# Joined router and value products, paired expert masks and a two-step load in a two-layer transformer kernel

## The edit

The router's weights are laid beside the value weights, 4 columns behind each half of 64, so one product of 136 columns makes both. The results of two token tiles share one bank, and two banks are used. The bias is added in two VectorE operations, one for each bank, and the values are copied by ScalarE in four operations, after both additions. The mask of an expert is read from 32 rows of the selection matrix, and its copy in rows 64 to 95 serves the second expert of a pair: masks of experts 1 and 2, and of 3 and 4, are issued one behind the other, ahead of the hidden products; those of 0, 5, 6 and 7 alone. The stores are reordered, so that each of the six carries copies of one part only and the last two carry one copy each. The first group is loaded in four transfers: five terms of each side after the first four stores, the sixth after the last two.

```diff
-K_TERMS = ((1, 5), (2, 3), (3, 0))
+K_TERMS = ((0, 1, 3), (1, 2, 2), (2, 0, 1))
...
-        add(b, "z1", "route1", 1)
+        for pair in range(2):
+            add(b, ("zv", pair), "v1_copied", 4)
         for j in range(4):
             add(b, ("rope", j), "rope", (1, 2, 4, 5)[j])
             if j == 2:
-                add(b, "pick", "route1", 7)
-        add(b, "v1", "v1_copied", 2)
...
                 for m, (part, first, n) in enumerate(Q_TERMS):
-                    parts, at = K_TERMS[m]
+                    kpart, at, copies = K_TERMS[m]
+                    stored = "parts_stored" if m < 2 else "last_parts_stored"
                     if m < 2:
                         sp.wait_ge(sem["rope_cast"], up("rope_cast", 2 * m + 1))
                     else:
                         sp.wait_ge(sem["rope"], up("rope", 9))
                     sp.dma_start(scratch[0, first:first + n].rearrange("m p t -> p m t"),
-                                 pq[:, 0, part:part + 1, :].broadcast_to([P, n, S])).then_inc(sem["q_parts_stored"], 16)
+                                 pq[:, 0, part:part + 1, :].broadcast_to([P, n, S])).then_inc(sem[stored], 16)
                     if m < 2:
                         sp.wait_ge(sem["rope_cast"], up("rope_cast", 2 * m + 2))
                     else:
                         sp.wait_ge(sem["rope"], up("rope", 10))
-                    sp.dma_start(scratch[1, at:at + parts].rearrange("m p t -> p m t"), pq[:, 1, 0:parts, :]).then_inc(sem["k_parts_stored"], 16)
+                    sp.dma_start(scratch[1, at:TERMS:2][0:copies].rearrange("m p t -> p m t"),
+                                 pq[:, 1, kpart:kpart + 1, :].broadcast_to([P, copies, S])).then_inc(sem[stored], 16)
+
+                def load_terms(j, first, last):
+                    sp.dma_start((QS, KS)[j][DH1 * first:DH1 * last, 0, :, :],
+                                 scratch[j, first:last].rearrange("m (d h) t -> (m d) h t", h=H)[:, 0:GH, :])\
+                        .then_inc(sem["parts_loaded0"], 16)
...
                     sp.wait_ge(s_keys, 1)
-                for g in range(LOADED):
+                sp.wait_ge(sem["parts_stored"], up("parts_stored", 64))
+                load_terms(0, 0, TERMS - 1)
+                load_terms(1, 1, TERMS)
+                sp.wait_ge(sem["last_parts_stored"], up("last_parts_stored", 32))
+                load_terms(0, TERMS - 1, TERMS)
+                load_terms(1, 0, 1)
+                for g in range(1, LOADED):
                     load_group(g)
...
-                o = claim("z1")
+                zv = [claim(("zv", pair)) for pair in range(2)]
                 if not more:
-                    unread_products(o, 10)
+                    unread_products(zv[0], 10)
                 pe.wait_ge(sem["x1T_copied"], up("x1T_copied", 1))
                 for t in range(NT):
-                    mm = pe.matmul(o[:, NE * t:NE * (t + 1)], xT[:, P * t:P * (t + 1)], wgate, start=True, stop=True)
-                mm.then_inc(sem["z1_made"], 1)
+                    mm = pe.matmul(zv[t // 2][:, ZV * (t % 2):ZV * (t % 2 + 1)], xT[:, P * t:P * (t + 1)], wzv, start=True, stop=True,
+                                   skip_group_check=True)
+                    if t % 2:
+                        mm.then_inc(sem["zv_made"], 1)
                 pe.wait_ge(sem["splits1"], up("splits1", 2))
                 for j in range(4):
                     o = claim(("rope", j))
                     three(o, [w[:, j, :] for w in qk1], [m[:, :] for m in xTs]).then_inc(sem["rope_in"], 1)
                     if j == 2:
                         turn(claim("pick"), lambda t: picks[:, 3 * 32 * t:3 * 32 * t + P],
-                             lambda t: pe.wait_ge(sem["route1"], up("route1", 6)) if t == 0 else None, BF16).then_inc(sem["pick_turned"], 1)
-                o = claim("v1")
-                for t in range(NT):
-                    mm = pe.matmul(o[:, P * t:P * (t + 1)], xT[:, P * t:P * (t + 1)], wv1, start=True, stop=True)
-                mm.then_inc(sem["v1_made"], 1)
+                             lambda t: pe.wait_ge(sem["route1"], up("route1", 7)) if t == 0 else None, BF16).then_inc(sem["pick_turned"], 1)
                 if more:
                     queries(up_next, claim_next, 0, range(Q_THIRD, HH))
...
-                pe.wait_ge(sem["route1"], up("route1", 8))
+                pe.wait_ge(sem["route1"], up("route1", 9))
+
+                def masks(experts):
+                    for r, e in enumerate(experts):
+                        rows = slice(64 * r, 64 * r + 32)
+                        pe.matmul(claim(("hidden", e)), selw[rows, e, :], gmT[rows, :], start=True, stop=False, skip_group_check=True)
 
                 def hidden(e):
-                    o = claim(("hidden", e))
-                    pe.matmul(o, selw[:, e, :], gmT[:, :], start=True, stop=False, skip_group_check=True)
+                    o = bank(b, ("hidden", e))
                     three(o, [w[:, e, :] for w in w1], [m[:, :] for m in xTs], first=False).then_inc(sem["hidden_made"], 1)
                     if e:
                         down1(e - 1)
 
+                masks([0])
                 hidden(0)
                 if more:
                     rough0(up_next, claim_next, 0)
-                for e in range(1, NE):
-                    if e not in EXPERT_AT.values():
+                dense = [e for e in range(1, NE) if e not in EXPERT_AT.values()]
+                for n in range(0, len(dense), 2):
+                    masks(dense[n:n + 2])
+                    for e in dense[n:n + 2]:
                         hidden(e)
...
-                        pe.wait_ge(sem[parts], up(parts, 32 * (g // LOADED + 1)))
+                        pe.wait_ge(sem[parts], up(parts, 32 * (g // LOADED + (2 if g % LOADED == 0 else 1))))
...
                     if slot in EXPERT_AT:
+                        masks([EXPERT_AT[slot]])
                         hidden(EXPERT_AT[slot])
...
-                scalar.wait_ge(sem["v1_made"], up("v1_made", 1))
-                for k in range(2):
-
-                    scalar.activation(v1g[:, :, :, k, :, VO * k:VO * k + DH1].rearrange("p t g h d -> p (t g) h d"),
-                                      bank(b, "v1").rearrange("p (n k h d) -> p n k h d", k=2, h=GH, d=DH1)[:, :, k, :, :],
-                                      ACT.Copy).then_inc(sem["v1_copied"], 1)
+                scalar.wait_ge(sem["zv_made"], up("zv_made", 2))
+                scalar.wait_ge(sem["route1"], up("route1", 2))
+                for pair in range(2):
+                    for k in range(2):
+                        scalar.activation(v1g[:, 2 * pair:2 * pair + 2, :, k, :, VO * k:VO * k + DH1].rearrange("p t g h d -> p (t g) h d"),
+                                          zv_parts(b, pair)[:, :, 0:P // 2].rearrange("p n (k h d) -> p n k h d", k=2, h=GH)[:, :, k, :, :],
+                                          ACT.Copy).then_inc(sem["v1_copied"], 1)
...
-                dve.wait_ge(sem["z1_made"], up("z1_made", 1))
-                bgw = bg.rearrange("p (o e) -> p o e", o=1).broadcast_to([P, NT, NE])
-                step(up, "route1", dve.tensor_tensor(R[1], bank(b, "z1")[:, 0:NT * NE].rearrange("p (t e) -> p t e", t=NT), bgw, ALU.add))
+                bgw = bg.rearrange("p (o g e) -> p o g e", o=1, g=2).broadcast_to([P, 2, 2, NE // 2])
+                for pair in range(2):
+                    dve.wait_ge(sem["zv_made"], up("zv_made", pair + 1))
+                    dve.tensor_tensor(R[1][:, 2 * pair:2 * pair + 2, :].rearrange("p t (g e) -> p t g e", g=2), zv_parts(b, pair)[:, :, P // 2:ZV // 2].rearrange("p (t g) e -> p t g e", t=2),
+                                      bgw, ALU.add).then_inc(sem["route1"], 1)
+                count["route1"] = 2
+                dve.wait_ge(sem["route1"], up("route1", 2))
...
-                step(up, "route1", dve.tensor_scalar(gm, ohT[0:NE, :], 1.0, -MASKED, ALU.subtract, ALU.mult))
+                step(up, "route1", dve.tensor_scalar(gm, ohT[0:64 + NE, :], 1.0, -MASKED, ALU.subtract, ALU.mult))
...
+    value, router = w[:, 2].reshape(P, P), g["L1_ffn_Wg"]
     out["small"] = np.ascontiguousarray(np.concatenate(
-        [w[:, 2].reshape(P, P), g["L1_attn_w_out"], np.eye(P, dtype=np.float32), g["L0_ffn_Wr"], g["L1_ffn_Wg"],
+        [value[:, 0:P // 2], router[:, 0:NE // 2], value[:, P // 2:P], router[:, NE // 2:NE], g["L1_attn_w_out"],
+         np.eye(P, dtype=np.float32), g["L0_ffn_Wr"],
...
-    out["selw"] = np.repeat(np.concatenate([np.tile(np.eye(NE, dtype=np.float32), (3, 1)), np.zeros((P - 24, NE), np.float32)], 0), P, 1)
+    out["selw"] = np.repeat(np.concatenate([np.tile(np.eye(32, NE, dtype=np.float32), (3, 1)), np.zeros((32, NE), np.float32)], 0), P, 1)
```

More of the change, by code:

```diff
@@ L32 @@
 VO = 16
+ZV = P + NE
 NB = 7
@@ L78 @@
     "stats1": 4, "moments1": 4, "biased1": 1, "scales1": 1, "xn1_ready": 4, "x1T_made": 1, "x1T_copied": 1, "splits1": 2,
```

(34 more changed lines are left out.)

## What the kernel has to compute

```python
x = L0_attn_x
xn = layernorm(x)
x = x + L0_attn(xn) + L0_ffn(xn)        # windowed attention, 8 gated experts
xn = layernorm(x)
# L1 attention: 16 heads of 8, rotary positions, causal
q, k, v = split(xn @ w_qkv, 3)
q, k = rope(q), rope(k)
att = softmax(where(causal_mask, -inf, q @ k.T / sqrt(8)))
a = (att @ v) @ w_out
# L1 experts: one of 8 for each token
idx = argmax(softmax(xn @ Wg + bg))
h = gelu(einsum('th,ehi->tei', xn, W1) + b1)
y = einsum('tei,eih->teh', h, W2) + b2
x = x + a + take(y, idx)
```

## Baseline

| | before |
|---|---|
| median of 3 runs | 1132.27 us (1131.09 to 1133.28) |
| profiled execution | 1132.61 us, span 1130.5 us |
| granted TensorE clock, mean | 0.995 |
| PE busy | 1072.6 us (95%), 14754 matmuls |
| VectorE (DVE) busy | 793.7 us (70%) |
| ScalarE (ACT) busy | 559.3 us (49%) |
| GpSimd (POOL) busy | 245.2 us (22%) |
| chain that ended last | PE 65%, DVE 13%, ACT 4%, DMA 4% |

### One profiled run, no edit

The page is one execution under the profiler, slowest core; times in us unless marked ns, Lnnn a source line. Parts: engine busy times, 40 slices in busy tenths (PEclk is TensorE's granted clock), DMA queues, the critical chain, the costliest instruction groups (busy, mean ns, idle before and its releaser), DMA issues.

```text
span 1130.5 us, 34936 instructions
## 1 busy us (share of the span) xinstructions
PE 1072.6 (95%) x14754; PEld 769.3 (68%) x14754; DVE 793.7 (70%) x1992; ACT 559.3 (49%) x1033; POOL 245.2 (22%) x537
## 2 busy tenths in 40 slices
PE   7899999999999999999999999999999999999998
PEld 6677747786477864778558775678746777477863
DVE  7778776677765776666867678667776678764673
ACT  4535465354643646445473455644466364643335
POOL 3121042111421113220241203401043110411113
PEclk8999999999999999999999999999999999999999
DMA  8000310012000120003100040100410003000220
GB/s 303 22 5 10 91 27 21 4 54 60 14 22 3 62 54 13 22 3 95 22 21 13 2 99 17 32 3 2 100 27 21 4 21 81 17 22 3 66 49 11
DMA packets 34846, 43.02 MB, mean 38 GB/s; under 512 B 3722, under 2 KB 29346, under 8 KB 34658
## 3 DMA queue, kind: packets, MB, share of 16 engines
q1 hardware_dynamic: 34692, 40.80, 13.3%
HBM read 25.58 MB, written 15.20 MB: 36 GB/s over the span
## 4 chain that ended last, share of the span: by engine, by line
PE 65%; DVE 13%; ACT 4%; DMA 4%; issue 3%; POOL 2%; SPq 1%; POOLq 0%; DVEq 0%; ACTq 0%
DVE mx L1638 9%; PE banks L585 7%; PE banks L569 7%; PE banks L961 6%; PE banks L571 6%; PE banks L570 6%; PE banks L945 4%; PE banks L732 4%; PE banks L773 3%; PE banks L801 3%; PE banks L933 3%; PE banks L578 3%; DMA KS<-scratch 2%; PE banks L829 2%; POOL big L1241 2%
## 5 line engine op out<-in xcount | busy, mean ns | idle before, releaser
L1638 DVE TENSOR_REDUCE mx<-banks 128x1 f32<-128x384 f32 (+3 forms) x352 | 204.6, 632 | 68.5 <-PE banks L933 67.2
L1181 ACT ACTIVATE big<-banks 128x512 f32<-128x512 f32 (+1 forms) x352 | 176.1, 560 | 104.0 <-PE banks L945 103.6
L1260 POOL TENSOR_SCALAR_AFFINE_SELECT big<-big 128x128 f32<-128x128 f32 (+2 forms) x352 | 123.6, 351 | 414.3 <-ACT big L1181 403.7
L1011 ACT ACTIVATE big<-banks 128x512 f32<-128x512 f32 x192 | 114.5, 598 | 136.2 <-PE banks L571 122.7
L1241 POOL TENSOR_SCALAR_AFFINE_SELECT big<-big 64x512 f32<-64x512 f32 x96 | 67.6, 705 | 293.3 <-ACT big L1098 283.1
L945 PE MATMUL banks<-QS,KS 98*128 98x256 bf16 (+3 forms) x512 | 113.3, 300 | 7.6 <-DMA QS<-mrows 4.9
L933 PE MATMUL banks<-KS,QS 96*128 96x384 bf16 (+3 forms) x512 | 117.0, 299 | 0.0
L1083 ACT ACTIVATE act<-banks 128x512 f32<-128x512 f32 x64 | 38.4, 600 | 133.1 <-PE banks L571 133.1
L961 PE MATMUL banks<-big 128*32 128x512 f32 (+3 forms) x1024 | 95.5, 445 | 8.4 <-POOL big L1260 8.1
L1155 ACT ACTIVATE act<-banks,small 128x512 f32<-128x512 f32 x64 | 43.9, 686 | 88.6 <-PE banks L571 88.6
L1499 DVE SCALAR_TENSOR_TENSOR x<-banks,rt,x 128x128 f32<-128x128 f32 x256 | 71.9, 344 | 10.2 <-PE banks L732 8.7
(11 more groups left out here) (233 smaller groups left out, 2140.8 us busy)
## 6 DMA issues: line engine op xcount, KB each, us to landing
scratch<-big SPq DMA_DIRECT2D x16, 384.0 KB, 3.0
QS<-scratch SPq DMA_DIRECT2D x32, 192.0 KB, 3.9
KS<-scratch SPq DMA_DIRECT2D x32, 192.0 KB, 4.7
scratch<-big SPq DMA_DIRECT2D x16, 256.0 KB, 2.4
xin<-in_x SPq DMA_DIRECT2D x8, 256.0 KB, 2.8
x<-in_x SPq DMA_DIRECT2D x8, 256.0 KB, 3.1
scratch<-big SPq DMA_DIRECT2D x16, 128.0 KB, 2.3
out<-hn SPq DMA_DIRECT2D x8, 256.0 KB, 2.4
```

Of the source, the lines that this page charges most:

```text
L1011: scalar.activation(dst, src, ACT.Copy).then_inc(sem[done], 1)
L1181: scalar.activation(ring[:, m % RING, 0:w * k], bank(b, ("scores1", m))[:, 0:w * k], ACT.Exp)\
L1260: pool.affine_select(out=block_, in_=block_, compare_op=ALU.is_ge, fill=0.0, base=0, pattern=[[0, k], [1, P]], channel_multiplier=-1).then ...
L1638: dve.reduce_max(mx1[:, 0, t, h0:h0 + k], bank(b, ("rough1", slot))[:, 0:w * k].rearrange("p (h k) -> p h k", h=k), AX)\
```

## Measured

The edit cost 1.6% of the run time.

The changed kernel takes 1150.38 us (median of 4 runs, 1148.17 to 1155.28) where the kernel before takes 1132.73 us (4 runs). The ratio is 1.0164, with a 95% interval of 1.0129 to 1.0199: slower by 17.7 us.

The account below looks back on a forecast made before the run. The prediction took TensorE's in-order queue to bound the kernel here, with ScalarE close beside it. Gains of 2.9 + 2.7 + 2.9 = 8.5 us gave 1124 us, range 1118 to 1129 us.

Parts of the forecast that it names:

- Joined values: Router and values: removing four value products frees 0.80 us a batch; ScalarE gives some back, leaving 2.9 us gained.
- The rival of the forecast: At ScalarE's value copies: a microsecond's delay makes TensorE wait for casts and early bank, 1137 us; slower had chance 0.05.
- Paired masks: Expert masks: two overlapping pairs save 0.44 us a batch, less 0.1 us for claiming a bank early; 2.7 us gained.
- Two-step load: First group's key load: smaller last stores and loads remove TensorE's whole wait for that group, 2.9 us gained.

## Afterwards

### Why the prediction was wrong

The forecast was 1124 us, a gain of 8.5 us in three terms of 2.9, 2.7 and 2.9 us. The measured time is 1150.38 us, 17.7 us slower than before. No term came in as forecast: the first two turned into losses, and the third gave nothing and cost time once the others were repaired. The main causes are the value copies that the next query product waits for, and the masks on 32 rows: with the copies alone moved ahead of the first rounding the kernel took 1136.3 us, with 128-row masks alone put back 1140.6 us, with both 1135.0 us, so the two together make 15.4 of the 17.7 us. What is then left of the change, the join and the two-step load, is not clear of the kernel before (ratio 0.9987 to 1.0029).

**Joined values, forecast 2.9 us gained.** Right: the joined products hid under the split of the activations (1.10 us from their start to the first rotary product, as before). Right as well: ScalarE became the limit next. The step that failed looked for that limit at the casts of the queries and not at the bank. Banks are claimed in turn, seven of them. Before, the query product behind the values took the bank of the router's logits, free after one early addition. Now that bank also holds values, and is free only after four copies that stand behind a rounding, which itself waits for the rotation. TensorE waited 11.4 us in seven batches, and the stretch from the last rotary product to the expert bias product grew by 0.97 us a batch, though the value products were gone from it. The rival of the forecast named the delayed copies, but as a delay of the casts; the copies themselves took 0.76 us, less than the 1.0 us estimated. The join by itself pays, and more than forecast: with the copies ahead of the rounding, and masks, stores and load as before, the kernel took 1128.2 us where the kernel before took 1133.7 us beside it (ratio 0.991 to 0.9955). There the stretch was 0.6 us shorter than before (1.21 for 1.83 us), of the 0.80 us that the forecast gave the value products. In the trace two of the seven waits had a stretch at half clock behind them (granted clock 0.50 from 114.7 to 118.1 us and from 944.2 to 947.5 us), which made the stretch from the first mask to the next 1.5 us longer each time. It did not follow every such wait: the kernel with 128-row masks put back waited as long, 11.5 us in seven batches, and its profile has no half clock behind any. That the waits cause the half clock is therefore not shown.

**Paired masks, forecast 2.7 us gained.** The two masks of a pair did overlap; they start as one step. The step that failed took 0.22 us as the price of a mask of any number of rows and left the switch out. From one 128-row mask to the next it is 1.80 us, of which 0.22 us are the mask and 1.58 us the hidden and down products. A lone mask of 32 rows among products of 128 rows holds TensorE 0.52 us (2.10 us from mask to mask, less 1.58), 0.30 us more than one of 128 rows. A pair holds it 0.54 us (3.70 us from pair to pair, less twice 1.58), more than the 0.44 us of two full masks. Only two pairs a batch shared that cost, and four masks paid it alone. In the kernel before, with its masks cut to 32 rows and nothing else, the time rose from 1132.7 to 1146.2 us. The Trainium skill, TensorEngine Tiling (Array Packing), section Key Properties, states that changing the tiling mode drains TensorE, while a change of tile alone does not. The traces agree: the next weight load waits 0.23 us behind a 32-row mask, and within a pair there is no such gap.

**Two-step load, forecast 2.9 us gained.** The forecast took all 2.9 us of TensorE's waits for loads of keys for the first group and had them gone. Only four waits of the six, 1.6 us, stood there; 1.2 us stood at the fourth group, which the change does not touch. And the first group's share did not go: by the starts of the masks around it TensorE stood 2.3 us before and 2.2 us after, though it came later by then; with 128-row masks alone put back it stood 7.3 us there. The step that failed reckoned by the bytes of the last transfers. With stores and load changed alone the first group landed 1.0 us later in the batch looked at, 19.5 for 18.5 us behind the router's first product. The loads now wait for the fourth store, which landed 2.2 us behind the issue of the last one, and the last load, 32 KB issued behind three others, needed 4.82 us against 3.94 us for the whole 192 KB before. Over eight batches the first product behind the load starts 0.3 us later a batch. Alone this is not clear of noise (1134.9 us, ratio 0.9992 to 1.0032). Once TensorE comes early it is: with 128-row masks and early copies the kernel takes 1135.0 us with the two-step load and 1128.2 us with the load of before.

**Add up.** In the two profiled executions the stretch from the router's first product to the first product of queries and keys grew from 18.73 to 20.58 us in the mean, 14.8 us over eight batches: 6.8 us the wait for the bank, net of the values taken out (7 x 0.97), 3.0 us the two stretches at half clock, and the other 5.0 us the masks. The masks among the rough products account for another 0.39 us a batch, 3.1 us. That makes 17.9 us. All other stretches together took 0.7 us less, among them a stretch at half clock that only the kernel before has (359.3 to 362.7 us) and one that only the changed kernel has (90.8 to 94.2 us). So the spans differ by 17.3 us, and the medians by 17.7 us.

### What to carry to other kernels

When two results are put into one bank, the bank is free only when the later of their readers is done, as the router's bank was here: follow the turn of the banks to the job that takes it next, and price that wait, not only the products that went away. One small tile or two between full-size products cost more than they save (0.52 and 0.54 us, for 0.22 and 0.44 us with full masks); three or more together were not measured. And a transfer split in two need not bring its last part sooner: here the stores that it was to overtake landed almost together, and the last part was issued behind the rest.

### What was not expected of the hardware

- A bf16 product of 32 rows and 512 columns between full ones holds TensorE 0.52 us, two of them on separate rows 0.54 us, one of 128 rows 0.22 us. All have records of 0.38 to 0.39 us, so the cost does not show in the duration of the record but in the starts around it.
- A 32 KB load issued behind two of 160 KB and one of 32 KB landed after 4.82 us; a 192 KB load issued behind one of 192 KB took 3.94 us.
- The granted clock fell to half behind two of seven idle waits of 1.6 us, and behind none in the profile with 128-row masks, which has the same waits. The kernel before has one such stretch too (359.3 to 362.7 us), behind an idle time of 1.7 us in another place. What tells these waits apart stays open.
